# Attention by pairs of key tiles, with identity matmuls in its tail, in an eight-core cross-attention and feed-forward kernel

## Chip, cores and metric

The kernel runs on the 8 cores of one Trainium2 chip. Each core computes one of the 8 batch elements; the cores exchange nothing. The metric is the device time in microseconds (us) of the slowest core. TensorE does matmuls, VectorE and ScalarE copy and transform, GpSimd helps with weights and gathers, and SyncE issues most of the loads.

## What is computed

Shapes per batch element: x is 224 x 1024, the context 750 x 1024. All is float32.

```python
def layer(x, ctx, seg):                       # 16 heads of 128, rope part of 64
    q = layernorm(x)
    kv_c = ctx @ W_kvc                        # 750 x 256
    q_c = q @ W_dq                            # 224 x 384
    q_nope, q_rope = heads(q_c @ W_uq), rope(heads(q_c @ W_qr))
    k_nope, v, k_rope = heads(kv_c @ W_uk), heads(kv_c @ W_uv), rope(kv_c @ W_kr)
    scores = (q_nope @ k_nope.T + q_rope @ k_rope.T) / sqrt(192)
    good = (k_ids <= seg) & (k_ids >= seg - 8)     # a window of 9 keys for each query
    attn = softmax(where(good, scores, -1e30))
    x = x + (attn @ v) @ W_o
    bw = where(W >= 0, 1, -1) * mean(abs(W), row)  # 1024 x 1024
    return x + layernorm(x) @ bw.T + bias
```

## The kernel before

W_uk is absorbed into the queries and W_uv is applied after the attention, so attention runs on the 256 compressed key columns. The 224 queries are cut into 32 groups of 7 queries, and two groups make a **tile** (NT = 16 tiles). For each tile GpSimd has gathered 128 rows of the key table from DRAM into `gathered_split` (`G`): 64 key slots for each of the two groups. Numbers are kept precise by splitting each operand into a high part (rounded by ScalarE) and a low part (the rest, by VectorE), so that one product is three matmuls (`three`, L986 to L988).

The work of tile t in the attention goes over four engines:

- TensorE, `keys_t` (L1090, L1093): 5 matmuls turn the gathered keys into PSUM banks 0 and 1. ScalarE, `keys_high` (L503, L504), copies them to SBUF in two instructions, VectorE, `keys_low` (L798), makes the low part of the rope keys.
- TensorE, `score` (L1165, L1172, L986 to L988): 10 matmuls into PSUM bank 2. ScalarE, `scores_copy` (L555), copies them in two instructions. TensorE, `turn` (L1186), transposes them.
- After two tiles (BT = 2) the softmax of the pair: VectorE `softmax_max` (L864, L866), ScalarE `exp` (L546), VectorE `softmax_norm` (L874, L876, L878).
- TensorE, `probs_t` (L1194), turns the probabilities back; ScalarE, `probs_high` (L565), and VectorE, `probs_low` (L884), split them with two instructions each, one for each group.
- TensorE, `weighted` (L986 to L988): 6 matmuls, probabilities times the values. ScalarE, `sums_high` (L570), and VectorE, `sums_low` (L890), split the sums.

The order on each engine is written out by hand and each engine runs it strictly in that order. In iteration t TensorE does `keys_t(t+1)`, `turn(t-1)`, `score(t)`, `probs_t(t-4)` and `weighted(t-5)` (LAG = 5). So `weighted` reads a tile whose low probabilities VectorE made in the iteration before. After the last tile the remaining probabilities and sums are worked off (the **tail**).

Then come three stages whose code the change leaves alone: the **value stage** (`value`, L986 to L988 on `split,w_high`, 96 matmuls), which waits for the last `sums_low`; the output projection (L1245, L1246, 32 loads of W_o, each into a slot that an earlier weight has to have left: SyncE waits for `w_used`); and the second layernorm with the feed-forward matmuls (L1275, L1278, L1283). TensorE's order runs through all of them. GpSimd makes low parts of the weights (L352), during the first half of the attention those of W_uv.

## Time and profile before

| | us |
|---|---|
| median of 3 runs (228.1 to 229.46) | 228.44 |
| profiled execution, its own time | 226.73 |
| its span, the slowest core (core 2) | 224.9 |
| spans of the 8 cores | 217.0 to 224.9 |
| TensorE busy, core 2 | 199.4 (89%) |
| VectorE, ScalarE, GpSimd busy, core 2 | 135.7, 120.3, 83.6 |

The span runs from the first to the last instruction of a core. Between it and the execution's own time lie 1.83 us. "Granted clock" is the share of full TensorE clock that the chip granted, 1.0 is 2.4 GHz and 0.5 is 1.2 GHz. In the profile, L numbers are lines of the kernel above, `ps` is PSUM, and a mean can hide instructions that overlap: a matmul is shown with its whole latency, though the next one starts before it ends.

### The profile page before, as it was taken

What the parts mean: (1) busy time and instruction counts of PE and PEld (TensorE: products, weight loads), DVE (VectorE), ACT (ScalarE), POOL (GpSimd) and SP (SyncE); (2) the same over time, 40 slices, a digit from 0 to 9 for tenths busy, and PEclk for the clock granted to TensorE, in tenths of its full rate; (3) what the DMA queues carried; (4) which work ended last, traced back from release to release, by engine and by line L of the source; (5) the groups of instructions that cost most, each with busy time, mean ns of one, the idle gap of its engine ahead of it and who ended that gap; (6) DMA issues with size and microseconds to landing.
All of it is one profiled execution on the core that took longest, in us unless ns stands there. A gap on an engine that the chain in (4) does not pass through costs nothing.

```text
span 224.9 us, 3836 instructions; the slowest of 8 cores (217.0 to 224.9 us)
## 1 busy us (share of the span) xinstructions
PE 199.4 (89%) x1312; PEld 185.8 (83%) x1312; DVE 135.7 (60%) x318; ACT 120.3 (53%) x287; POOL 83.6 (37%) x86
## 2 busy tenths in 40 slices
PE   0499999999999999889999976799999999797993
PEld 0388887999999998779989975799998889695993
DVE  0001678543987768547777787436532559967585
ACT  0221324713675567668888876237669754703360
POOL 9801111106575573599910000004424454901312
PEclk9999999999999999999999996569999999999999
DMA  6999953466999998350342535035899999300004
GB/s 99 291 308 311 328 192 108 123 219 182 270 298 298 302 274 323 105 182 1 98 103 93 180 93 172 17 93 144 238 313 298 325 315 381 142 0 3 0 10 157
DMA packets 20617, 41.55 MB, mean 185 GB/s; under 512 B 2456, under 2 KB 8327, under 8 KB 20598
## 3 DMA queue, kind: packets, MB, share of 16 engines
q1 hardware_dynamic: 16746, 33.23, 47.1%
q0 software_dynamic: 1280, 5.24, 7.4%
q10 hardware_dynamic: 2572, 2.83, 4.2%
q8 instruction: 11, 0.18, 0.3%
q14 instruction: 8, 0.07, 0.1%
HBM read 38.46 MB, written 2.84 MB: 184 GB/s over the span
## 4 chain that ended last, share of the span: by engine, by line
PE 48%; DVE 20%; DMA 17%; ACT 6%; issue 6%; POOL 3%; ACTq 0%; POOLq 0%
PE ps L1043 9%; DMA w_raw<-in_wo 6%; PE ps L1111 6%; PE ps L1245 5%; PE ps L986 4%; PE ps L988 4%; PE ps L1074 4%; PE ps L987 4%; DMA w_raw<-in_uk 4%; DMA split_f<-in_ctx 4%; DMA gathered_split<-key_table,idx 3%; DVE probs_t L884 3%; PE ps L1246 2%; PE ps L1283 2%; DVE split L890 2%
## 5 line engine op out<-in xcount | busy, mean ns | idle before, releaser
L352 POOL TENSOR_TENSOR w_low<-w_raw,w_high 128x512 fp32r<-128x512 f32 x32 | 43.0, 1348 | 80.0 <-ACT w_high L431 79.3
L1245 PE MATMUL ps<-heads_split,w_high 128*128 128x448 f32 x128 | 41.2, 378 | 2.5 <-DVE w_low L637 1.6
L431 ACT ACTIVATE w_high<-w_raw 128x512 fp32r<-128x512 f32 x40 | 25.0, 629 | 19.2 <-DMA w_raw<-in_wo 11.3
L1246 PE MATMUL ps<-heads_split,w_low 128*128 128x224 f32 x128 | 34.0, 266 | 0.0
L1043 PE MATMUL ps<-split_f 128*125 128x256 f32 x96 | 25.9, 412 | 8.8 <-DMA split_f<-in_ctx 8.8
L1245 PEld LDWEIGHTS ps<-heads_split,w_high 128*128 128x128 f32 x128 | 24.0, 188 | 5.8 <-DVE w_low L637 1.9
L1111 PE MATMUL ps<-parts,w_raw 128*128 128x224 f32 x144 | 28.6, 353 | 0.0
L1043 PEld LDWEIGHTS ps<-split_f 128*125 128x125 f32 x96 | 18.4, 204 | 11.5 <-DMA split_f<-in_ctx 8.8
L1111 PEld LDWEIGHTS ps<-parts,w_raw 128*128 128x128 f32 x144 | 26.6, 190 | 0.1
L637 DVE TENSOR_TENSOR w_low<-w_raw,w_high 128x512 fp32r<-128x512 f32 x16 | 15.6, 979 | 16.0 <-ACT w_high L431 15.9
L1246 PEld LDWEIGHTS ps<-heads_split,w_low 128*128 128x128 f32 x128 | 24.4, 191 | 0.0
L377 POOL DMA_INDIRECT gathered_split<-key_table,idx x16 | 15.4, 961 | 3.9 <-issue 3.2
L1283 PE MATMUL ps<-gathered_split,split 128*128 128x224 f32 x128 | 15.1, 277 | 1.2 <-ACT gathered_split L438 1.0
L1283 PEld LDWEIGHTS ps<-gathered_split,split 128*128 128x128 f32 x128 | 14.6, 192 | 1.7 <-issue 1.3
L1172 PE MATMUL ps<-split,parts_split 128*128 128x224 f32 x96 | 14.8, 288 | 0.3 <-DVE split L845 0.3
L373 POOL TENSOR_TENSOR gathered<-parts 125x64 f32<-125x64 f32 x12 | 3.6, 319 | 28.4 <-DVE parts L758 28.4
L768 DVE TENSOR_TENSOR gathered_split<-ps,gathered_split 125x256 fp32r<-125x256 f32 x6 | 2.5, 425 | 18.2 <-ACT gathered_split L473 18.2
L884 DVE TENSOR_TENSOR probs_t<-ps,probs_t 64x112 fp32r<-64x112 f32 x32 | 8.7, 271 | 7.0 <-ACT probs_t L565 6.7
L1172 PEld LDWEIGHTS ps<-split,parts_split 128*128 128x128 f32 x96 | 12.1, 192 | 0.6 <-DVE split L845 0.5
L986 PE MATMUL ps<-probs_t,gathered_split 128*128 128x224 f32 x32 | 10.9, 339 | 1.8 <-DVE probs_t L884 1.8
L986 PE MATMUL ps<-split,w_high 128*128 128x224 f32 x32 | 10.3, 323 | 1.4 <-DVE split L890 1.4
L890 DVE TENSOR_TENSOR split<-ps,split 128x448 fp32r<-128x448 f32 x16 | 9.9, 624 | 2.0 <-ACT split L570 1.6
(162 smaller groups left out, 478.9 us busy)
## 6 DMA issues: line engine op xcount, KB each, us to landing
w_raw<-in_wo SPq DMA_DIRECT2D x32, 256.0 KB
gathered<-in_ffn SPq DMA_DIRECT2D x8, 512.0 KB, 3.8
split_f<-in_ff SPq DMA_DIRECT2D x8, 512.0 KB, 6.9
w_raw<-in_uq SPq DMA_DIRECT2D x16, 192.0 KB
split_f<-in_ctx SPq DMA_DIRECT2D x5, 500.0 KB, 12.0
w_raw<-in_uk SPq DMA_DIRECT2D x8, 256.0 KB
w_raw<-in_uv SPq DMA_DIRECT2D x8, 256.0 KB
w_raw<-in_dq SPq DMA_DIRECT2D x6, 256.0 KB
```

The costliest lines, as they stand in the source:

```text
L352: pool.tensor_tensor(WLO[:, u % NW, 0:WIDTH[u]], WRAW[:, u % NW, 0:WIDTH[u]], WHI[:, u % NW, 0:WIDTH[u]].bitcast(f32), ALU.subtract).then_ ...
L377: pool.indirect_dma_start(out=G[:, t, :].bitcast(f32), out_offset=None, in_=table, in_offset=bass.IndirectOffsetOnAxis(ap=IDX[:, t:t + 1], ...
L431: act.activation(WHI[:, u % NW, 0:WIDTH[u]], WRAW[:, u % NW, 0:WIDTH[u]], ACT.Copy).then_inc(S["w_hi_act"], 1)
L637: dve.tensor_tensor(WLO[:, u % NW, 0:WIDTH[u]], WRAW[:, u % NW, 0:WIDTH[u]], WHI[:, u % NW, 0:WIDTH[u]].bitcast(f32), ALU.subtract).then_i ...
L884: ins = dve.tensor_tensor(PT[half, t % PTR, 1, :, g, :], PS[half, pt_bank(t), 0:ROWS_S].rearrange("p (h q) -> p h q", q=QG), PT[half, t % ...
L986: pe.matmul(out_, whi, xhi, start=first, stop=False)
L1043: last = pe.matmul(PS[0:CK, 6 + e, 0:KVC], CTX[:, c, CK * k:CK * (k + 1)], KVW[:, k, :], start=(k == 0), stop=(k == KD - 1))
L1111: last = pe.matmul(dst, raw_tile(u, k), QCF[:, k, :], start=(k == 0), stop=(k == KC - 1))
L1172: pe.matmul(dst, KT[:, t % KTR, zk, w, :], queries, start=False, stop=False)
L1245: pe.matmul(out_, whi, x2, start=first, stop=False)
L1246: return pe.matmul(out_[:, 0:N], wlo, x2[:, 0:N], start=False, stop=final)
L1283: return pe.matmul(psn(ff_bank[m]), w, Y[:, k, z, :], start=(k == 0 and z == 0), stop=(k == KD - 1 and z == 1))
```

## The change

Everything is between the queries and the value stage, apart from two calls in front of the feed-forward matmuls.

- The order goes by pairs n (8 iterations instead of 16). LAG is now 2 pairs. In iteration n TensorE does `keys_t(2n+1)`, `turn(n-1)`, `score(2n)`, `probs_t(n-2)`, `keys_t(2n+2)`, `score(2n+1)` and then `weighted` of both tiles of pair n-2.
- `keys_high` is one instruction of 640 columns instead of 384 and 256. `scores_copy`, `probs_high` and `probs_low` are two instructions for a pair, twice as wide, instead of four. Each pair's scores lie in one PSUM bank, 2 or 4 by turns; the turned scores have bank 3, the turned probabilities bank 5.
- The counters for `s_copy`, `turn_mm`, `pt_mm`, `pt_hi` and `pt_lo` count pairs.
- `warm(count, bank)` is new: `count` matmuls of the identity with itself, 128 columns, whose result nobody reads. It is called with 5, 16, 10 and 10 in the tail, with 6 and 9 around the means of the second layernorm.

```diff
-LAG = 5
+LAG = 2
...
-                act.activation(KT[:, t % KTR, 0, :, :], PS[:, 0, 0:KW].rearrange("p (w n) -> p w n", w=1 + KV), ACT.Copy).then_inc(S["kt_hi"], 1)
-                act.activation(KT[:, t % KTR, 1, 1:1 + KV, :], PS[:, 1, 0:KVC].rearrange("p (w n) -> p w n", w=KV), ACT.Copy).then_inc(S["kt_kv_lo"], 1)
+                act.activation(KT[:, t % KTR, 0:1 + 2 * KV, :], TURNED_KEYS, ACT.Copy).then_inc(S["kt_hi"], 1)
...
-                    ins = act.activation(ST[half, t % 2, :], PS[half, 2, ROWS_S * g:ROWS_S * (g + 1)], ACT.Copy)
+                    scores = PS[half, s_bank(n), 0:BT * GPT * ROWS_S].rearrange("p (i g n) -> p i g n", i=BT, g=GPT)
+                    ins = act.activation(ST[half, n % 2, :, :], scores[:, :, g, :], ACT.Copy)
...
-            for t in range(NT - 1):
-                n, i = t // BT - 1, t % BT
-                keys_low(t + 1)
-                if n >= 0 and i == BT - 1:
-                    softmax_norm(n)
-                if n >= 0 and i == 0:
-                    softmax_max(n)
-                if t >= LAG - 1:
-                    probs_low(t - LAG + 1)
-                if t >= LAG:
-                    sums_low(t - LAG)
+            for n in range(NB):
+                if n:
+                    softmax_max(n - 1)
+                keys_low(BT * n + 1)
+                if n:
+                    softmax_norm(n - 1)
+                if n >= LAG:
+                    probs_low(n - LAG)
+                if n < NB - 1:
+                    keys_low(BT * n + 2)
+                if n >= LAG:
+                    for t in range(BT * (n - LAG), BT * (n - LAG + 1)):
+                        sums_low(t)
...
+            def warm(count, bank):
+
+                for _ in range(count):
+                    pe.matmul(PS[:, bank, 0:128], IDENT_R[:, :], IDENT_R[:, :], start=True, stop=True)
...
-            for t in range(NT):
-                if t + 1 < NT:
-                    keys_t(t + 1)
-                if t:
-                    turn(t - 1)
-                score(t)
-                if t >= LAG - 1:
-                    probs_t(t - LAG + 1)
-                if t == NT - 1:
-                    turn(t)
-                if t >= LAG:
-                    weighted(t - LAG)
+            for n in range(NB):
+                keys_t(BT * n + 1)
+                if n:
+                    turn(n - 1)
+                score(BT * n)
+                if n >= LAG:
+                    probs_t(n - LAG)
+                if n < NB - 1:
+                    keys_t(BT * n + 2)
+                score(BT * n + 1)
+                if n >= LAG:
+                    for t in range(BT * (n - LAG), BT * (n - LAG + 1)):
+                        weighted(t)
+            probs_t(NB - 2)
+            warm(5, 0)
+            turn(NB - 1)
+            for t in range(NT - 2 * BT, NT - BT):
+                weighted(t)
+            warm(16, 0)
+            probs_t(NB - 1)
+            warm(10, 0)
+            for t in range(NT - BT, NT):
+                weighted(t)
+            warm(10, 2)
...
             pe.wait_ge(S["x_add"], 1)
+            warm(6, 7)
             pe.wait_ge(S["x_chain"], 4)
```

VectorE in the middle of the attention, before: one pair of tiles. L884 writes the low probabilities, L890 the low sums, L798 the low keys, L864 and L866 are `softmax_max`, L874 to L878 `softmax_norm`.

```order
L884 TENSOR_TENSOR probs_t<-ps,probs_t 64x16x7
L890 TENSOR_TENSOR split<-ps,split 128x2x224 [waits cs_hi]
L798 TENSOR_TENSOR parts_split<-ps,parts_split 128x128 [waits kt_hi]
L864 TENSOR_REDUCE stat<-ps 112x4 [waits turn_mm,pt_mm]
L866 TENSOR_TENSOR parts<-ps,stat 112x256 [waits sm_max]
L884 TENSOR_TENSOR probs_t<-ps,probs_t 64x16x7 [waits pt_hi]
L884 TENSOR_TENSOR probs_t<-ps,probs_t 64x16x7
L890 TENSOR_TENSOR split<-ps,split 128x2x224 [waits cs_hi]
L798 TENSOR_TENSOR parts_split<-ps,parts_split 128x128 [waits kt_hi]
L874 TENSOR_REDUCE stat<-parts 112x4 [waits sm_exp]
L876 RECIPROCAL stat<-stat 112x4 [waits sm_sum]
L878 TENSOR_TENSOR parts<-parts,stat 112x256 [waits sm_rec]
```

The same place of the changed kernel, where L882 writes the low probabilities, L888 the low sums, L795 the low keys, and L861 to L875 are the softmax:

```order
L888 TENSOR_TENSOR split<-ps,split 128x2x224 [waits cs_hi] x2
L861 TENSOR_REDUCE stat<-ps 112x4 [waits turn_mm,pt_mm]
L863 TENSOR_TENSOR parts<-ps,stat 112x256 [waits sm_max]
L795 TENSOR_TENSOR parts_split<-ps,parts_split 128x128 [waits kt_hi]
L871 TENSOR_REDUCE stat<-parts 112x4 [waits sm_exp]
L873 RECIPROCAL stat<-stat 112x4 [waits sm_sum]
L875 TENSOR_TENSOR parts<-parts,stat 112x256 [waits sm_rec]
L882 TENSOR_TENSOR probs_t<-ps,probs_t 64x2x16x7 [waits pt_hi]
L882 TENSOR_TENSOR probs_t<-ps,probs_t 64x2x16x7
L795 TENSOR_TENSOR parts_split<-ps,parts_split 128x128 [waits kt_hi]
```

Both `sums_low` now stand in front of `softmax_max`, and the low probabilities behind `softmax_norm`, once for the pair.

TensorE in the middle of the attention, before: `probs_t`, `weighted`, and the next tile's keys.

```order
L1194 MATMUL ps<-consts,parts 128x112 [waits pt_lo,sm_norm]
L986 MATMUL ps<-probs_t,gathered_split 128x224 [waits cs_lo,pt_lo]
L987 MATMUL ps<-probs_t,gathered_split 128x224
L988 MATMUL ps<-probs_t,gathered_split 128x224
L986 MATMUL ps<-probs_t,gathered_split 128x224
L987 MATMUL ps<-probs_t,gathered_split 128x224
L988 MATMUL ps<-probs_t,gathered_split 128x224
L1090 MATMUL ps<-consts,gathered_split 128x128 [waits kt_kv_lo,kt_lo,g_dma10]
L1093 MATMUL ps<-ident_r,gathered_split 128x128 x4
L1186 MATMUL ps<-consts,parts 112x128 [waits sm_sub,s_copy]
```

And of the changed kernel, from `probs_t` (L1193) over keys (L1090, L1092) and scores (L1164, L1171, L982 to L984) to `weighted` of the same pair:

```order
L1193 MATMUL ps<-consts,parts 128x112 [waits pt_lo,sm_norm]
L1193 MATMUL ps<-consts,parts 128x112
L1090 MATMUL ps<-consts,gathered_split 128x128 [waits kt_lo,g_dma10]
L1092 MATMUL ps<-ident_r,gathered_split 128x128 x4
L1164 MATMUL ps<-query_onehot,mask 128x224 [waits kt_lo]
L1171 MATMUL ps<-split,parts_split 128x224 x6
L982 MATMUL ps<-heads_split,parts_split 128x224
L983 MATMUL ps<-heads_split,parts_split 128x224
L984 MATMUL ps<-heads_split,parts_split 128x224
L982 MATMUL ps<-probs_t,gathered_split 128x224 [waits cs_lo,pt_lo]
```

Between the turned probabilities and the matmuls that read them there is now one tile's keys and scores; before, `weighted` read probabilities that were turned one iteration earlier.

TensorE in the tail of the changed kernel, behind the matmuls of `weighted` of tile 13:

```order
L984 MATMUL ps<-probs_t,gathered_split 128x224
L989 MATMUL ps<-ident_r 128x128 x16
L1193 MATMUL ps<-consts,parts 128x112 [waits pt_lo,sm_norm]
L1193 MATMUL ps<-consts,parts 128x112
L989 MATMUL ps<-ident_r 128x128 x10
L982 MATMUL ps<-probs_t,gathered_split 128x224 [waits pt_lo]
```

The 16 identity matmuls stand ahead of the last pair's `probs_t`, the 10 behind it; they have no wait of their own.

## Rows read from the trace of the kernel before

**Rows 1.** Page, slices of 5.6 us: granted clock of core 2, tenths

```profile
PEclk9999999999999999999999996569999999999999
```

**Rows 2.** Cores: span, mean granted clock

```profile
core 2: 224.9 us, clock 0.970
core 7: 220.4 us, clock 0.985
```

**Rows 3.** Line L1165 (first matmul of a score), core 2, then core 7: ns, starts

```profile
L1165 PE MATMUL ps<-query_onehot,mask x16: 259/259/271, 90.9 to 130.5; 128*128 128x224 bf16 x16
...
L1165 PE MATMUL ps<-query_onehot,mask x16: 259/259/410, 93.1 to 132.1; 128*128 128x224 bf16 x16
```

**Rows 4.** Line L986, value stage, core 2, then core 7

```profile
L986 PE MATMUL ps<-split,w_high x32: 275/286/527, 144.2 to 157.9; 128*128 128x224 f32 x32
...
L986 PE MATMUL ps<-split,w_high x32: 273/283/357, 143.8 to 155.0; 128*128 128x224 f32 x32
```

**Rows 5.** Line L1245, output projection, core 2, then core 7

```profile
L1245 PE MATMUL ps<-heads_split,w_high x128: 365/375/475, 158.2 to 202.0; 128*128 128x448 f32 x128
...
L1245 PE MATMUL ps<-heads_split,w_high x128: 365/375/470, 155.4 to 197.4; 128*128 128x448 f32 x128
```

**Rows 6.** Windows, core 2, tail: busy PE, PEld, DVE, ACT, POOL, clock, DMA

```profile
136.20:144.20 8.00, 5.57 (x27) 4.99 (x26) 5.40 (x13) 3.59 (x9) 0.00 (x0) 0.51 0.43 133
```

**Rows 7.** Timeline, TensorE, core 2: start, length, instructions

```profile
105.42 0.64 PE L1093 MATMUL ps<-ident_r,gathered_split 128*128 128x128 f32 x4
...
106.02 0.26 PE L1165 MATMUL ps<-query_onehot,mask 128*128 128x224 bf16 x1
...
107.13 0.26 PE L1194 MATMUL ps<-consts,parts 112*128 112x112 f32 x1
...
107.94 0.64 PE L1093 MATMUL ps<-ident_r,gathered_split 128*128 128x128 f32 x4
...
127.80 0.64 PE L1093 MATMUL ps<-ident_r,gathered_split 128*128 128x128 f32 x4
```

**Rows 8.** Timeline, VectorE, ScalarE and GpSimd, core 2

```profile
109.77 1.29 POOL L352 TENSOR_TENSOR w_low<-w_raw,w_high 128x512 fp32r<-128x512 f32 x1
...
110.58 0.41 DVE L874 TENSOR_REDUCE stat<-parts 112x4 f32<-112x256 f32 x1
...
111.23 0.66 DVE L878 TENSOR_TENSOR parts<-parts,stat 112x256 f32<-112x256 f32 x1
...
111.81 0.55 DVE L884 TENSOR_TENSOR probs_t<-ps,probs_t 64x112 fp32r<-64x112 f32 x2
...
112.39 0.62 DVE L890 TENSOR_TENSOR split<-ps,split 128x448 fp32r<-128x448 f32 x1
...
113.13 0.41 DVE L864 TENSOR_REDUCE stat<-ps 112x4 f32<-112x256 f32 x1
...
113.58 0.42 DVE L866 TENSOR_TENSOR parts<-ps,stat 112x256 f32<-112x256 f32 x1
...
114.04 0.42 ACT L546 ACTIVATE parts<-parts 112x256 f32<-112x256 f32 x1 [0.78 <-DVE parts L866]
...
117.06 0.43 DVE L878 TENSOR_TENSOR parts<-parts,stat 112x256 f32<-112x256 f32 x1
```

**Rows 9.** Groups by form, core 2, 105 to 130 us: busy, mean ns

```profile
L503 ACT ACTIVATE parts_split<-ps 128x384 fp32r<-128x384 f32 x9 | 4.4, 486 | 0.0
```

**Rows 10.** Lines L607 (core 2) and L919 (core 7): ns min/median/max

```profile
L607 ACT ACTIVATE heads_split<-ps x16: 337/357/359, 145.8 to 158.4; 128x224 fp32r<-128x224 f32 x16
...
L919 DVE TENSOR_TENSOR heads_split<-ps,heads_split x16: 380/391/392, 145.2 to 156.0; 128x224 fp32r<-128x224 f32 x16
```

**Rows 11.** Timeline, core 2: from a `weighted` to its `sums_high`

```profile
133.06 0.28 PE L988 MATMUL ps<-probs_t,gathered_split 128*128 128x224 f32 x1
133.38 0.54 ACT L570 ACTIVATE split<-ps 128x448 fp32r<-128x448 f32 x1 [0.52 <-PE ps L988]
```

**Rows 12.** Timeline, core 2: means and first feed-forward matmuls

```profile
203.86 1.02 PE L1278 MATMUL ps<-x_sb,consts 128*128 128x224 f32 x4 [0.60 <-DVE x_sb L928]
205.88 0.79 PE L1283 MATMUL ps<-gathered_split,split 128*128 128x224 f32 x5 [0.99 <-ACT gathered_split L438]
```

More of the change, by code:

```diff
@@ L575, in magnitude @@
                 act.activation(FFR[:, m, :], FFR[:, m, :], ACT.Abs, accum_out=ALPHA[:, m:m + 1]).then_inc(S["alpha_abs"], 1)
[L577 to L593 removed]
+            for n in range(NB):
+                keys_high(BT * n + 1)
+                if n:
+                    exp(n - 1)
+                if n >= LAG:
+                    probs_high(n - LAG)
+                if n < NB - 1:
+                    keys_high(BT * n + 2)
+                scores_copy(n)
+                if n >= LAG:
+                    for t in range(BT * (n - LAG), BT * (n - LAG + 1)):
+                        sums_high(t)
+            probs_high(NB - 2)
             exp(NB - 1)
[L595 removed]
+            for t in range(NT - 2 * BT, NT - BT):
                 sums_high(t)
+            probs_high(NB - 1)
             for t in range(NT - BT, NT):
[L598 to L599 removed]
                 sums_high(t)
@@ L890, in sums_low @@
                 dve.tensor_tensor(CS[:, 1, :, t, :], ps2(pv_bank(t)), CS[:, 0, :, t, :].bitcast(f32), ALU.subtract).then_inc(S["cs_lo"], 1)
[L892 to L905 removed]
+            for n in range(NB):
[11 more added lines that the diff above has]
+                        sums_low(t)
+            probs_low(NB - 2)
             softmax_max(NB - 1)
[L907 to L909 removed]
             softmax_norm(NB - 1)
[L911 removed]
+            for t in range(NT - 2 * BT, NT - BT):
+                sums_low(t)
+            probs_low(NB - 1)
             for t in range(NT - BT, NT):
[L913 to L914 removed]
                 sums_low(t)
@@ L1171, in score @@
                         queries = QL[:, zq, w - 1, GPT * t:GPT * (t + 1), :, :].rearrange("p g h q -> p (g h q)")
-                        pe.matmul(dst, KT[:, t % KTR, zk, w, :], queries, start=False, stop=False)
+                        pe.matmul(dst, KT[:, t % KTR, (K_LO if zk else K_HI) + w - 1, :], queries, start=False, stop=False)
                 if t == 0:
```

145 lines of the change are left out of this document (60 added, 85 removed).

## The prediction, written before the changed kernel ran

> **What bounds the kernel now.** I read the list of cores first. The time is that of the slowest core, and core 2 ends at 224.9 us with a mean granted clock of 0.970, while core 7 ends at 220.4 [rows 2]. The slices of the page place the loss of clock on core 2 in slices 25 to 27, about 135 to 151 us [rows 1], and the window of the tail shows 0.51, which is the 1.2 GHz level [rows 6]. Then I looked at where the stages start on both cores. From the first to the last score takes 39.6 us on core 2 and 39.0 on core 7 [rows 3]. From the last score to the value stage takes 13.7 and 11.7 us [rows 3, 4], the value stage 14.0 and 11.6 [rows 4, 5]. So at the low level core 2 loses 2.0 us in the tail and 2.4 in the value stage, 4.4 together. From the first output matmul to the end are 66.7 us on core 2 and 65.0 on core 7 [rows 2, 5]: what is late by then stays late. Core 7, which starts the scores last and keeps the full clock in these stages, is the floor for a change that only rescues the clock: 220.4.
>
> Inside the loop, the timeline of TensorE shows one tile without a stall: from keys to the next tile's keys are 107.94 - 105.42 = 2.52 us, of which keys and turn take 0.60, the score 1.11, and probabilities with `weighted` 0.81 [rows 7]. A pair would need 5.04. But from 105.42 to 127.80 four pairs pass, 5.60 each [rows 7]. The rest are waits on VectorE and ScalarE.
>
> **Fewer, wider instructions.** A copy of 224 columns out of PSUM takes ScalarE 0.357, VectorE's subtraction of that width 0.391 [rows 10], and two of 112 columns take VectorE 0.55 [rows 8]. So `probs_low` costs 0.75 for a pair instead of 1.10 (bounds for the two wide ones: 0.55 if width were free, 0.78 by the 128-partition row; I take 0.75, as the second starts a little before the first ends). The keys' copy of 640 columns lies between 0.49, ScalarE's row for 384 [rows 9], and 0.87; by the slope between 0.357 at 224 and 0.486 at 384 it is 0.69. ScalarE then needs 2 x 0.69 for keys, four of 0.357 for scores and probabilities, 0.42 for exp and two of 0.54 for sums: 4.3 us a pair. That is below TensorE's 5.04 and buys nothing by itself, because ScalarE wasn't full either.
>
> **The new order.** What counts is the closed chain. In the changed kernel VectorE does both `sums_low` of a pair, then `softmax_max`, the keys, `softmax_norm`, `probs_low`; and `weighted` of both tiles waits for that `probs_low` in the same iteration. One turn of it: `weighted` of two tiles 1.40 (12 matmuls, a little over 0.11 each, and 0.07 after a wait). From the end of its issue to ScalarE 0.21 (0.32 from the start of the last matmul, less its own 0.11) [rows 11]. `sums_high` 0.55 and 0.04 to VectorE [rows 11]. The second `sums_low` 0.61; `softmax_max` from 113.13 to 114.00, 0.87; exp with its hand-overs 0.49; `softmax_norm` 0.65 to its last instruction and 0.43 for that one, 1.08 [rows 8]; `probs_low` 0.03 + 0.75; 0.04 to TensorE. Sum: 1.40 + 0.21 + 0.59 + 0.61 + 0.87 + 0.49 + 1.08 + 0.78 + 0.04 = 6.07 us a pair, against 5.60. TensorE's 5.04 fit inside, with two stalls: about 0.5 before the second keys, which wait for `keys_low` behind `softmax_max`, and 0.4 before `weighted`. While GpSimd works on weights, `softmax_norm`'s last instruction takes 0.66 instead of 0.43 [rows 8], which adds 0.23 to a pair there, in both kernels.
>
> The multiply with two SBUF inputs slows beside GpSimd. The Trainium skill (SBUF — State Buffer, SBUF: two separate sides) says that such a VectorE instruction and a GpSimd one lock each other out of a shared port pair for a whole instruction. The row agrees that there is a cost, 0.23 us, and does not show a whole instruction's wait.
>
> I walk the loop with these lengths from the first score. The first step (with its longer first score) takes 4.0 us to the keys of tile 3, the second, without probabilities, 4.65, the third, with the first `weighted`, 6.3: 14.9 at the keys of tile 7. Four turns of 6.07 and two times 0.23 for GpSimd's stretch give 39.7 at the keys of tile 15, and 2.6 more to the last score: 42.3 where core 7 had 39.0. **Loop: +3.3.**
>
> **The tail.** From the last score: it ends at 1.1, `weighted` of tiles 10 and 11 waits for `probs_low` until 2.1 and ends at 3.5. Pair 6 is turned behind it; ScalarE does the last sums until 4.3 and `probs_high` until 5.0, VectorE `probs_low` until 5.8, then `softmax_max` of pair 7 until 6.65, exp until 7.1, `softmax_norm` until 8.2. `weighted` of 12 and 13 runs from 5.8 to 7.2, the 16 identity matmuls behind it at 0.12 each ((0.64 - 0.28) / 3 [rows 7]; at least 0.05 if weights cost nothing) until about 9.0. So they hold `probs_t` of pair 7 back by 0.75, since `softmax_norm` is done at 8.2. Then 0.2 for it and 0.2 to ScalarE, 0.73, `probs_low` 0.78 until 10.85, `weighted` until 12.3, sums until 13.7, and the value stage at 13.8 against 11.7. **Tail: +2.1.** The 5 and both groups of 10 end before what follows them is ready: 1.2 us against waits of 1.2 to 1.8. The 6 stand in front of L1275, in the wait for VectorE's additions before L1278, the 9 (1.1 us) between L1278 and L1283; there the wait is 0.99 [rows 12], so they cost between 0 and 0.1.
>
> **The clock.** On core 2 TensorE was waiting for much of the 4 us before its clock fell. With identity matmuls the same stretch of the tail is filled better, but the 1.2 us before `weighted` of tile 12 stay empty. I take it that the full level holds there: +0 on core 7, and a gain of 4.4 on a core like core 2.
>
> **Sum.** On the latest core with full clock: 93.1 + 42.3 + 13.8 + 11.6 + 65.0 = 225.8 us of span. Core 2, rescued, ends earlier, since it starts the scores 2.2 earlier. Against 224.9 that is +0.9; with the 1.83 outside the span 227.6 against 226.73. The median of the runs is 228.44, 1.7 above the profiled execution, so the forecast is 228.44 + 0.9 = 229.3. The rescue of 4.4 and the longer attention of 5.4 meet.
>
> **The rivals.** (a) *The clock falls all the same.* The loop now leaves TensorE waiting 1.0 of 6.07 us instead of 0.56 of 5.60, and the tail keeps its wait of 1.2. If a late core falls to 1.2 GHz, the 4.4 come back: 229.3 + 4.4 = 233.7, or 231.5 if only one of tail and value stage runs low. It decides from one late core on, since the slowest core is the time. Against it speaks that six other cores went through the old tail at full clock.
> (b) *The loop keeps its 5.60 us a pair*, because the wider instructions or the hand-overs cost less than I put, or because VectorE catches up. Then the loop's +3.3 shrinks to the ramp's 1.0 or so, the tail's +2.1 to perhaps 1.2, and 228.44 - 4.5 + 2.2 gives about 226; at best 225. For it speaks that VectorE has 4.6 us of work in 6.07.
> (c) *TensorE becomes the bound* with 5.04 a pair, as the cut in instructions would have it: 4 x 0.56 less than core 7's loop, so about 228.44 - 4.5 - 2.2 = 221.7. Against it speaks the closed chain, which has 1.0 us more.
> (d) *GpSimd blocks VectorE's multiply for its own whole instruction*, 1.29 us [rows 8], in the three pairs under its work: 3 x (1.29 - 0.23) = 3.2 on top, 232.5. The pages' rule quoted above would do that. The row with 0.66 speaks against it.
>
> **How the numbers follow.** The forecast, with its own range 227.5 to 231, has 0.42; (a) 0.23; (b) 0.23; (c) 0.07; (d) 0.05. The range leaves out (c) and the ends of (a) and (b): 224.5 to 233.0. About 1% is what a measurement of this kernel can tell from no change, here 226.2 to 230.7. Faster takes (c) and nearly all of (b), 0.27; slower (a), (d) and the upper end of the forecast, 0.32; the same 0.41.
>
> **What would show it.** In the changed kernel's timeline the starts of the first keys matmul of odd tiles should lie 6.0 to 6.3 us apart from tile 7 on; first to last score 42 us; last score to value stage 13.8; `probs_t` of pair 7 should start right behind the 16 identity matmuls, without a wait. The list of cores should show clocks near 1.0 through the value stage and a slowest span near 226. Pairs of 5.6 or less would refute the chain; a span over 228 with a clock of 0.5 in the tail would be rival (a).

## The result and the profile after

The changed kernel takes 231.27 us (median of 20 runs) where the kernel before took 228.70 on the same chip: a ratio of 1.0119, with a 95% interval of 1.0072 to 1.0166. It is slower by 1.2%; the interval excludes no change, though it reaches down to 0.7%. The forecast was 229.3, "the same". The time lies in the whole range of 224.5 to 233.0, but 0.3 above the forecast's own 227.5 to 231. Ratios, here and below, compare only fast runs with fast runs of the kernel before on the same chip, so they are not the quotients of the medians in us, which are over all runs, and the profiled execution of the changed kernel counts as slow, its two dies being 1.1% apart. It took 232.39 us with a span of 230.6 on core 6. Its long projection, of which more below, shows in the profiled executions of the other kernels too. The list of cores of the kernel after, which answers to [rows 2]:

```profile
core 2: 224.3 us, clock 1.000
...
core 4: 229.1 us, clock 0.990
...
core 6: 230.6 us, clock 0.983
core 7: 223.7 us, clock 0.996
```

Core 2, the latest of before, has its clock back. The latest core is now another one. The first and last starts of the lines that open the stages, on core 2 and then on core 6 (nanoseconds shortest/median/longest, then the starts), answer to [rows 3, 4, 5]:

```profile
L1164 PE MATMUL ps<-query_onehot,mask x16: 256/264/271, 91.0 to 132.6; 128*128 128x224 bf16 x16
L982 PE MATMUL ps<-split,w_high x32: 276/284/353, 146.6 to 157.7; 128*128 128x224 f32 x32
L1247 PE MATMUL ps<-heads_split,w_high x128: 365/375/474, 158.1 to 201.4; 128*128 128x448 f32 x128
```

```profile
L1164 PE MATMUL ps<-query_onehot,mask x16: 256/264/273, 92.7 to 134.2; 128*128 128x224 bf16 x16
L982 PE MATMUL ps<-split,w_high x32: 276/284/353, 148.2 to 159.4; 128*128 128x224 f32 x32
L1247 PE MATMUL ps<-heads_split,w_high x128: 365/375/741, 159.7 to 207.7; 128*128 128x448 f32 x128
```

On core 2 the loop (first to last score) takes 132.6 - 91.0 = 41.6 us, the tail 14.0, the value stage 158.1 - 146.6 = 11.5, the projection 201.4 - 158.1 = 43.3. On core 6 the first three are the same, but its projection takes 48.0. Worked out in this way for all eight cores, and for all kernels of this study:

| kernel | loop | tail | value stage | projection | cores below full clock: tail or value / projection |
|---|---|---|---|---|---|
| before | 39.0 to 39.8 | 11.7 (two cores 13.5, 13.7) | 11.5 to 11.6 (two cores 14.0, 14.2) | 41.8 to 44.5 | 2 / 1 |
| after | 40.9 to 41.6 | 14.0 | 11.4 to 11.5 | 42.7 to 48.0 | 0 / 3 |

From the last output matmul to the end are 22.9 to 23.1 us on every core after, as on nearly all before. So the profile has three messages: the loop is 1.9 us longer and the tail 2.3; the clock of tail and value stage is full on all cores; and a place that the change does not touch, the projection, is now up to 48.0 us long, and below full clock on three cores.

The loop first. ScalarE and VectorE in the timeline of core 2, one pair of tiles, where L571 and L888 are the high and low sums, L861 and L863 `softmax_max`, L545 exp, L871 to L875 `softmax_norm`, L566 and L882 the turned probabilities, L503 and L795 the keys:

```profile
111.73 1.22 ACT L571 ACTIVATE split<-ps 128x448 fp32r<-128x448 f32 x2 [0.38 <-PE ps L984]
112.31 1.30 DVE L888 TENSOR_TENSOR split<-ps,split 128x448 fp32r<-128x448 f32 x2 [1.28 <-ACT split L571]
112.92 0.70 ACT L503 ACTIVATE parts_split<-ps 128x640 fp32r<-128x640 f32 x1
113.53 0.41 DVE L861 TENSOR_REDUCE stat<-ps 112x4 f32<-112x256 f32 x1
114.31 0.28 DVE L795 TENSOR_TENSOR parts_split<-ps,parts_split 128x128 fp32r<-128x128 f32 x1
114.43 0.42 ACT L545 ACTIVATE parts<-parts 112x256 f32<-112x256 f32 x1 [0.81 <-DVE parts L863]
114.74 0.30 PE L1090 MATMUL ps<-consts,gathered_split 128*128 128x128 f32 x1 [0.32 <-DVE parts_split L795]
114.88 0.42 DVE L871 TENSOR_REDUCE stat<-parts 112x4 f32<-112x256 f32 x1 [0.29 <-ACT parts L545]
115.55 0.43 DVE L875 TENSOR_TENSOR parts<-parts,stat 112x256 f32<-112x256 f32 x1
115.89 0.79 DVE L882 TENSOR_TENSOR probs_t<-ps,probs_t 64x224 fp32r<-64x224 f32 x2
116.73 0.38 PE L982 MATMUL ps<-probs_t,gathered_split 128*128 128x224 f32 x1 [0.17 <-DVE probs_t L882]
117.70 1.22 ACT L571 ACTIVATE split<-ps 128x448 fp32r<-128x448 f32 x2 [0.38 <-PE ps L984]
118.27 1.30 DVE L888 TENSOR_TENSOR split<-ps,split 128x448 fp32r<-128x448 f32 x2 [1.27 <-ACT split L571]
```

From one L888 to the next are 5.96 us, and the chain can be walked round: low sums to `softmax_max` 1.22, that to exp 0.90, exp to `softmax_norm` 0.45, that to `probs_low` 1.01, to `weighted` 0.84, to the high sums 0.97, to the low sums 0.57. TensorE waits twice, 0.32 before the second keys and 0.17 before `weighted`. VectorE waits 1.28 for the sums, and then has everything to do at once.

The tail on core 2, TensorE, to be read with [rows 6]; L989 are the identity matmuls, L1193 turns probabilities:

```profile
136.19 0.76 PE L989 MATMUL ps<-ident_r 128*128 128x128 f32 x5
138.33 0.37 PE L982 MATMUL ps<-probs_t,gathered_split 128*128 128x224 f32 x1 [1.15 <-DVE probs_t L882]
139.77 1.91 PE L989 MATMUL ps<-ident_r 128*128 128x128 f32 x16
141.51 0.38 PE L1193 MATMUL ps<-consts,parts 112*128 112x112 f32 x2
141.66 1.31 PE L989 MATMUL ps<-ident_r 128*128 128x128 f32 x10
143.57 0.37 PE L982 MATMUL ps<-probs_t,gathered_split 128*128 128x224 f32 x1 [0.60 <-DVE probs_t L882]
145.00 1.24 PE L989 MATMUL ps<-ident_r 128*128 128x128 f32 x10
```

The projection on core 6. L1247 is the output matmul, L634 the low part of a weight, L924 an addition to the residual, L934 the signs of the feed-forward weights:

```profile
189.94 2.20 DVE L924 TENSOR_TENSOR x_sb<-x_sb,ps 128x896 f32<-128x896 f32 x2
192.18 0.63 DVE L946 TENSOR_TENSOR gathered<-x_sb 128x448 f32<-128x448 f32 x1
192.72 1.76 DVE L934 TENSOR_SCALAR split<-split_f 128x1024 fp32r<-128x1024 f32 x1
194.41 2.35 DVE L634 TENSOR_TENSOR w_low<-w_raw,w_high 128x512 fp32r<-128x512 f32 x2
196.21 0.74 PE L1247 MATMUL ps<-heads_split,w_high 128*128 128x448 f32 x1 [3.27 <-DVE w_low L634]
```

VectorE does four things in its written order. The one that TensorE waits for, the first of the two L634, is the last of them. TensorE stands 3.27 us. Not all of that is order: this L634 takes 1.75 us by itself, beside a subtraction of GpSimd, where one without a neighbour takes 0.69. Behind the wait the granted clock is 0.50 from 196.2 to 199.0 us, the 1.2 GHz level: this matmul takes 0.74 us, against 0.47 for the first one after a wait at full clock.

### The profile page after: what moved, and what is told of

The parts are those of the page before. It is cut to its first block, busy times and chain, and to the rows that moved or that the text cites. A ratio compares the mean times of both kernels' runs of the same rounds, so it can differ in the third digit from the quotient of the medians.

```text
span 230.6 us, 3858 instructions; the slowest of 8 cores (223.7 to 230.6 us)
## 1 busy us (share of the span) xinstructions
PE 204.6 (89%) x1368; PEld 190.3 (83%) x1368; DVE 134.8 (58%) x302; ACT 114.6 (50%) x239; POOL 83.3 (36%) x86
## 4 chain that ended last, share of the span: by engine, by line
PE 52%; DVE 20%; DMA 13%; ACT 7%; issue 4%; POOL 1%; ACTq 0%; POOLq 0%
PE ps L1044 9%; PE ps L1247 8%; DMA w_raw<-in_uk 6%; PE ps L982 5%; PE ps L1110 5%; PE ps L1075 4%; PE ps L984 4%; PE ps L983 4%; PE ps L1248 4%; DMA split_f<-in_ctx 3%; DMA w_raw<-in_wo 3%; DVE probs_t L882 2%; PE ps L1288 2%; ACT split L571 2%; DVE parts L875 2%
## 5 line engine op out<-in xcount | busy, mean ns | idle before, releaser
L352 POOL TENSOR_TENSOR w_low<-w_raw,w_high 128x512 fp32r<-128x512 f32 x32 | 42.3, 1325 | 81.4 <-ACT w_high L431 80.7
L1247 PE MATMUL ps<-heads_split,w_high 128*128 128x448 f32 x128 | 44.1, 398 | 4.0 <-DVE w_low L634 3.6
L1248 PE MATMUL ps<-heads_split,w_low 128*128 128x224 f32 x128 | 35.2, 275 | 0.0
L431 ACT ACTIVATE w_high<-w_raw 128x512 fp32r<-128x512 f32 x40 | 25.0, 628 | 20.3 <-DMA w_raw<-in_wo 11.9
L1044 PE MATMUL ps<-split_f 128*125 128x256 f32 x96 | 26.5, 420 | 8.7 <-DMA split_f<-in_ctx 8.7
L1247 PEld LDWEIGHTS ps<-heads_split,w_high 128*128 128x128 f32 x128 | 25.6, 200 | 7.4 <-DVE w_low L634 4.1
L1044 PEld LDWEIGHTS ps<-split_f 128*125 128x125 f32 x96 | 18.9, 209 | 11.6 <-DMA split_f<-in_ctx 8.7
L1248 PEld LDWEIGHTS ps<-heads_split,w_low 128*128 128x128 f32 x128 | 25.9, 202 | 0.0
L634 DVE TENSOR_TENSOR w_low<-w_raw,w_high 128x512 fp32r<-128x512 f32 x16 | 14.0, 880 | 15.4 <-ACT w_high L431 15.0
L888 DVE TENSOR_TENSOR split<-ps,split 128x448 fp32r<-128x448 f32 x16 | 9.9, 624 | 9.9 <-ACT split L571 9.6
L1288 PEld LDWEIGHTS ps<-gathered_split,split 128*128 128x128 f32 x128 | 14.6, 192 | 0.6 <-POOL gathered_split L413 0.4
L1171 PE MATMUL ps<-split,parts_split 128*128 128x224 f32 x96 | 14.8, 288 | 0.0
L982 PE MATMUL ps<-probs_t,gathered_split 128*128 128x224 f32 x32 | 9.6, 299 | 4.3 <-DVE probs_t L882 4.3
L503 ACT ACTIVATE parts_split<-ps 128x640 fp32r<-128x640 f32 x16 | 11.3, 705 | 2.4 <-PE ps L1092 2.1
L1171 PEld LDWEIGHTS ps<-split,parts_split 128*128 128x128 f32 x96 | 12.1, 193 | 0.3 <-DVE split L842 0.2
L571 ACT ACTIVATE split<-ps 128x448 fp32r<-128x448 f32 x16 | 8.6, 544 | 6.6 <-PE ps L984 5.7
## 6 DMA issues: line engine op xcount, KB each, us to landing
w_raw<-in_dq SPq DMA_DIRECT2D x6, 256.0 KB, 13.4
```

What stands on the lines that cost most here:

```text
L352: pool.tensor_tensor(WLO[:, u % NW, 0:WIDTH[u]], WRAW[:, u % NW, 0:WIDTH[u]], WHI[:, u % NW, 0:WIDTH[u]].bitcast(f32), ALU.subtract).then_ ...
L431: act.activation(WHI[:, u % NW, 0:WIDTH[u]], WRAW[:, u % NW, 0:WIDTH[u]], ACT.Copy).then_inc(S["w_hi_act"], 1)
L571: act.activation(CS[:, 0, :, t, :], ps2(pv_bank(t)), ACT.Copy).then_inc(S["cs_hi"], 1)
L634: dve.tensor_tensor(WLO[:, u % NW, 0:WIDTH[u]], WRAW[:, u % NW, 0:WIDTH[u]], WHI[:, u % NW, 0:WIDTH[u]].bitcast(f32), ALU.subtract).then_i ...
L982: pe.matmul(out_, whi, xhi, start=first, stop=False)
L1044: last = pe.matmul(PS[0:CK, 6 + e, 0:KVC], CTX[:, c, CK * k:CK * (k + 1)], KVW[:, k, :], start=(k == 0), stop=(k == KD - 1))
```

## The experiments

Three causes are put to the test: T1, the pair is a closed chain of about 6 us through VectorE's order; T2, the identity matmuls keep the clock, and 16 of them are too many; T3 (formed after the result was known), the projection's wait for a low part is what costs the rest. The stages of each run, from its profiled execution:

| run | loop | tail | value stage | projection | us | ratio to before, interval |
|---|---|---|---|---|---|---|
| no identity matmuls | 40.7 to 41.6 | 14.8 to 14.9 | 13.1 to 14.3 | 41.6 to 43.5 | 233.6 | 1.0265 [1.0149, 1.0381] |
| before + identity matmuls | 39.1 to 39.9 | 11.7 to 11.8 | 11.4 to 11.5 | 43.5 to 47.3 | 226.52 | 0.9916 [0.9818, 1.0014] |
| probabilities first | 38.7 to 40.2 | 13.3 to 13.4 | 11.4 to 11.5 | 41.9 to 47.1 | 227.68 | 1.0072 [1.0015, 1.0128] |
| keys, probabilities first | 39.2 to 39.7 | 13.7 to 13.8 | 11.4 to 11.5 | 42.3 to 45.9 | 227.31 | 1.0042 [0.9983, 1.0102] |
| 8 for 16 | 40.9 to 41.8 | 13.3 to 13.4 | 11.4 to 11.5 | 42.1 to 49.2 | 229.62 | 1.0013 [0.9951, 1.0075] |
| narrow | 42.3 to 42.5 | 14.6 (one 15.8) | 11.4 to 11.6 | 42.0 to 47.6 | 232.42 | 1.0207 [1.0131, 1.0283] |
| low part first | 40.7 to 41.5 | 13.9 to 14.0 | 11.4 to 11.5 | 42.0 to 43.5 | 228.92 | 1.0066 [1.0017, 1.0115] |
| before + low part first | 39.1 to 39.5 | 11.7 (three 12.6 to 13.7) | 13.0 to 14.2 (one 11.4) | 41.6 to 44.2 | 226.45 | 0.9896 [0.9831, 0.9962] |
| before + both | 39.1 to 39.8 | 11.7 to 11.8 | 11.4 to 11.5 | 42.3 to 44.5 | 224.07 | 0.9855 [0.9780, 0.9929] |
| GpSimd late | 37.6 to 38.3 | 13.7 to 13.8 | 11.4 to 11.5 | 42.4 to 47.0 | 226.37 | 0.9920 [0.9877, 0.9963] |
| changed + three | 39.2 to 39.7 | 13.0 to 13.1 | 11.4 to 11.5 | 42.4 to 44.1 | 225.10 | 0.9850 [0.9790, 0.9909] |
| before + three | 38.3 to 39.8 | 11.9 | 11.4 to 11.6 | 42.2 to 44.6 | 224.94 | 0.9838 [0.9784, 0.9892] |

The intervals are wide: a core's start and its clock in the projection differ from run to run. With a full clock the other stages of kernels with the same code there repeat to 0.2 us in tail and value stage and to about 1 us in the loop. So verdicts on a mechanism rest on its stage, where the intervals overlap.

**The identity matmuls out.** The changed kernel with the loop of L989 taken out.

```diff
-                for _ in range(count):
-                    pe.matmul(PS[:, bank, 0:128], IDENT_R[:, :], IDENT_R[:, :], start=True, stop=True)
+                pass
```

> The changed kernel without any identity matmul, all else the same. Theory (the identity matmuls hold the clock in the tail and cost 0.7 us there): first to last score stays at 41.5 us, last score to value stage is 13.3 instead of 14.0 on cores with full clock, and at least one core of the profile shows a granted clock near 0.5 in the tail and a value stage of about 14 us instead of 11.5; time up by 1 to 3.5 us against the changed kernel, 232 to 235. Rival (the clock would hold without them): no core falls in the tail, and the time goes down by 0.7, to about 230.5.

Measured: 233.6 us. The list of cores of this kernel, and core 2 from the last score to the value stage, to be read with [rows 6]:

```profile
core 0: 228.5 us, clock 0.976
...
core 5: 227.9 us, clock 0.963
core 6: 224.8 us, clock 0.977
...
132.60:147.50 14.90, 9.14 (x53) 7.87 (x53) 8.72 (x20) 6.60 (x16) 0.00 (x0) 0.72 0.27 86
```

All eight cores drop: clock 0.70 to 0.78 in the tail, 0.78 to 0.86 in the value stage, where in the profile of the kernel before only two did. That is more than one execution's chance: in the runs that the ratios compare, 22 of 24 cores have a mean clock below 0.98 without identity matmuls, 97 of 320 in the kernel before, and 0 of 112 in the changed kernel. So TensorE's clock falls behind the waits of the changed tail on nearly every core, and the identity matmuls hold it up. Taking them out costs 0.8 to 0.9 us in the tail and 1.6 to 2.8 in the value stage. The interval of the time overlaps that of the changed kernel, so this rests on clock and stages.

**Identity matmuls in the kernel before.** Its loop and order untouched, 4, 6, 6 and 10 in the waits of its tail.

```diff
+            warm(4, 2)
             for n in range(NB - 2, NB):
...
+                warm(6, 2 if n == NB - 2 else 0)
                 for t in range(BT * n, BT * (n + 1)):
                     weighted(t)
+            warm(10, 0)
```

> The kernel before with identity matmuls in its tail's waits alone (4 and 6 ahead of and behind the turning of pair 6, 6 behind that of pair 7, 10 ahead of the value stage). Theory (clock rescue is worth 4.4 us on a late core): no core falls in the tail or value stage, first to last score stays at 39 to 39.6 us, last score to value stage at 11.7, time about 224.5 to 226 where the kernel before has 228.5. Rival (the slowest core of most runs is slow for another cause, such as a clock that falls in the output projection): time within 1 us of the kernel before.

Measured: 226.52. The ratio is 0.8% less, but its interval reaches 1.0014, so the time alone does not tell it from no change. Tail and value stage are at full clock and shortest on all cores, as expected; but the projection takes 43.5 to 47.3, and is longer than the 41.8 to 44.5 of before. This was the sign that the loss of the changed kernel also had a place in the projection.

**The order in the loop.** Two runs: ScalarE's and VectorE's work on the probabilities of an earlier pair ahead of the softmax of the last one, and in the second run the keys ahead too. VectorE in the first:

```diff
                 if n:
                     softmax_max(n - 1)
                 keys_low(BT * n + 1)
-                if n:
-                    softmax_norm(n - 1)
                 if n >= LAG:
                     probs_low(n - LAG)
+                if n:
+                    softmax_norm(n - 1)
```

> The changed kernel with the low (and high) probabilities of pair n-2 ahead of softmax_norm (and exp) of pair n-1 on VectorE (and ScalarE); nothing else moves. Theory (the closed chain weighted, sums, softmax_max, exp, softmax_norm, probs_low sets 5.97 us a pair): norm leaves the chain, a pair takes 5.55 us (TensorE 5.04 and its 0.5 before the second keys), first to last score 39.2 to 39.6 us, time 2 us below the changed kernel. Rival (the loop is set by something else, such as ScalarE's or the hand-overs' number): a pair stays at 5.9 or more and the time at the changed kernel's 231.

In the second `keys_low` also stands ahead of `softmax_max`.

> As the run with probabilities first, and the low keys of the odd tile ahead of softmax_max. Theory: TensorE's wait before the second keys goes too, a pair takes 5.2 to 5.4 us, first to last score 37.5 to 38.3 us, last score to value stage stays near 14, time 3.5 to 4 us below the changed kernel, 227 to 228. Rival: a new wait takes its place (probs_low behind a softmax_max that starts later) and a pair stays at 5.5 or more, time 229 or more.

Measured: 227.68 and 227.31, the loop about 1.7 us shorter than with the change as it was (38.7 to 40.2 and 39.2 to 39.7, against 40.9 to 41.6). On core 3 of the second, keys of odd tiles start at 113.49, 118.93 and 124.38:

```profile
118.93 0.64 PE L1092 MATMUL ps<-ident_r,gathered_split 128*128 128x128 f32 x4
...
124.38 0.64 PE L1092 MATMUL ps<-ident_r,gathered_split 128*128 128x128 f32 x4
```

That is 5.45 a pair in place of 5.96. With nothing but the order changed the pair loses 0.5 us, so the order and not the work sets the pair (T1). The first run has the same 5.45 on its core 3 (L1090 at 110.50, 115.95 and 121.39). So the keys ahead of `softmax_max` gave the pair nothing, where 5.2 to 5.4 was expected. And in the second run the pair that ends at 113.49 takes 5.97, so the loop misses the expected 37.5 to 38.3. That led to the run on GpSimd below.

**8 identity matmuls for 16.**

```diff
-            warm(16, 0)
+            warm(8, 0)
```

> The changed kernel with 8 identity matmuls in place of the 16 that stand ahead of the turning of the last pair's probabilities. In the changed kernel those 16 take 1.91 us (139.77 to 141.68 on core 2), and the norm's last multiply, for which that turning waits, ends at 140.77. Theory (the matmuls outlast the wait that they fill): 8 end at about 140.7, the turning follows the multiply at once, the tail goes from 14.0 to 13.3 us, the clock stays at full speed there, and the time falls by 0.7, from about 231.0 on this chip to 230.3. Rival (the 16 are needed): the granted clock falls in tail and value stage on some cores, tail 14.8, value stage 13 to 14, time 233.

Measured: the tail is 13.3 to 13.4 on all cores and the clock there stays 1.00. The stage gives back the 0.6 to 0.7 that were expected. The time of the runs fell by more (ratio 1.0013 against 1.0119), with overlapping intervals, so the stage decides.

**What width alone is worth.** The order by pairs stays, the copies are tile by tile again.

```diff
-                    ins = act.activation(ST[half, n % 2, :, :], scores[:, :, g, :], ACT.Copy)
+                    for i in range(BT):
+                        ins = act.activation(ST[half, n % 2, i, :], scores[:, i, g, :], ACT.Copy)
```

and likewise in `probs_high` and `probs_low`.

> The changed kernel in its order by pairs, but with the copies of the scores, of the turned probabilities and their low parts made tile by tile: four instructions of half the width in place of two, three times per pair. The order and the identity matmuls stay. Theory (width saves what it seems to, and the loop is a closed chain through ScalarE and VectorE): each split pair of instructions costs about 0.1 to 0.15 us more, so a pair of tiles takes 6.3 us in place of 5.97, the loop 43.5 in place of 41.4, the time rises by about 2.3 to 233.3. Rival (the loop is bound by the order and by waits, and the width is hidden): pair 5.97, loop 41.4, time 231.0.

Measured: pairs of 6.11 and 6.09 us (core 3, keys at 114.75, 120.86, 126.95), loop 42.4, tail 14.6. `probs_low` takes 0.92 for four instead of 0.79 for two. Width is worth 0.14 us a pair, about 1.0 in the loop and 0.6 in the tail (on core 3 the tail is 15.8, with a granted clock of 0.89 there in spite of the identity matmuls): less than half of what was expected of the loop, as only what stands in the chain counts.

**The low part first.** One line outside the change.

```diff
                         dve.tensor_tensor(XSUM[:, 0:2, :], X[:, 0:2, :], X[:, 2:4, :], ALU.add).then_inc(S["x_chain"], 1)
+                        split(at("wo", unit + 1))
                 split(at("wo", unit))
                 signs(v)
```

> The changed kernel with one line more, outside the change: in the projection VectorE makes the low part of weight unit 25 before the signs of the sixth piece of the feed-forward weights, not after. In the changed kernel and in the kernel before TensorE waits 1.3 to 3.3 us for that low part. Theory (this wait is what lengthens the projection and lets the clock fall behind it): the wait becomes 1.5 us or less, the projection takes 41.5 to 42.5 us on all cores with a full clock (43 to 48 in the changed kernel), and the time falls from 231.0 to about 228.5. Rival (the projection is fed by the weights' transfers, and the wait only stands in for theirs): projection 43 to 48 as before, time 231.

Measured: 228.92. On core 3 of this kernel TensorE's wait is

```profile
193.16 0.47 PE L1248 MATMUL ps<-heads_split,w_high 128*128 128x448 f32 x1 [1.03 <-DVE w_low L634]
```

and the list of cores reads

```profile
core 0: 222.0 us, clock 0.996
...
core 3: 224.7 us, clock 0.998
```

The projection takes 42.0 to 43.5 on all cores, and none falls in it. The wait is at most 1.43 us, and 48.0 on core 6 of the changed kernel is what no core has any more. The ratio, 1.0066 [1.0017, 1.0115], overlaps the changed kernel's 1.0119 [1.0072, 1.0166], so that the median is about 2 us lower is not shown by the times alone. The rival, a projection bound by the weights' transfers, would have kept 43 to 48. In the kernel before the same line alone:

> The kernel before with nothing but the low part of weight unit 25 made ahead of the signs. Theory A (its last cores are those whose clock fell in tail and value stage, and there the projection had no wait to lose): they keep tail 13.7 and value stage 14, the projection goes from 42 to 43.8 down to 41.5 to 42.5 us, the time is 227.5, 0.8 below the kernel before (228.3), and the 4.2 us that the kernel with both edits gained come mostly from the pair of them. Theory B (the moved low part is worth its 2.4 us alone): 225.9.

Measured: 226.45. The time fell by about as much as the second theory said (ratio 1.0% less [0.4, 1.7]), but where the gain lies is not shown: in the profiled execution the projection is hardly shorter than before (41.6 to 44.2 against 41.8 to 44.5), and seven cores lost clock in tail or value stage. And both edits in the kernel before:

> The kernel before with identity matmuls in its tail (as in the run of the kernel before with identity matmuls alone, 226.5 us) and with the low part of weight unit 25 made before the signs. Theory: the loop stays 39 to 40, tail 11.7, value stage 11.5, and the projection, which with a full clock in the value stage took 43.5 to 47.3 us, takes 42 to 43; the time is about 224.5. Rival (projection bound by transfers): 226.5, as without the moved low part.

Measured: 224.07. Tail and value stage are at full clock on all cores: tail 11.7 to 11.8, value stage 11.5, projection without a fall. Over all profiled executions, a clock below full in the projection shows on 19 of 72 cores where the signs come first (nine kernels), and on 0 of 40 where the low part does (five kernels). The 19 cores had all waited 1.80 to 3.34 us for a low part of VectorE; seven others with waits of 1.89 to 3.34 kept their clock. So this wait is what lets the clock fall there (T3), though not each time. With the low part first it is at most 1.7 us.

**GpSimd out of the way.** In the run with keys and probabilities first, GpSimd's splits of W_uv start only when 8 tiles are weighted.

```diff
             for t in range(G_EARLY, NT):
                 gather(t)
+            pool.wait_ge(S["pv_mm"], 8)
             split(len(UNITS))
```

> The changed kernel with the keys' and the probabilities' instructions first, and with GpSimd's sixteen splits of the value weights (16 us in a row, at 96.7 to 112.8 on core 3 of that kernel) held back until 8 tiles are weighted. Theory (GpSimd's subtractions hold up VectorE's multiply of 256 columns, which took 0.95 to 1.07 us beside them and 0.42 without): the first pairs of tiles fall from 5.95 to 5.45 us with multiplies of 0.42, and the pairs under the moved splits rise to 5.95; the loop stays within 0.5 us of 39.5, and the tail, where the splits now end, may be 0 to 1 us longer; time 227.3 to 228.5. Rival (the slow first pairs have another cause, the start of the loop or the gathers): first pairs 5.95 and last 5.45 wherever the splits stand.

Measured: pairs of 5.45, 5.44, 5.45, 5.45 (core 3, keys at 101.31, 106.76, 112.20, 117.65, 123.10), loop 37.6 to 38.3, and the tail no longer than in the run without this edit: a gain of 1.6 us where none was expected, and beyond both intervals (0.9963 against 0.9983). GpSimd on core 3 of this kernel, and VectorE's multiply (L876) next to it:

```profile
125.55 0.42 DVE L876 TENSOR_TENSOR parts<-parts,stat 112x256 f32<-112x256 f32 x1
130.88 0.61 POOL L349 CAST w_high<-w_raw 128x512 fp32r<-128x512 f32 x1
130.99 0.79 DVE L876 TENSOR_TENSOR parts<-parts,stat 112x256 f32<-112x256 f32 x1
135.47 1.27 POOL L352 TENSOR_TENSOR w_low<-w_raw,w_high 128x512 fp32r<-128x512 f32 x1
136.07 0.95 DVE L876 TENSOR_TENSOR parts<-parts,stat 112x256 f32<-112x256 f32 x1
```

The cast ends at 131.49 and the multiply at 131.78; the subtraction at 136.74 and the multiply at 137.02. Each time the multiply ends 0.28 to 0.29 us behind GpSimd's instruction, however long that had still to run. In the run without this edit three multiplies of the loop took 1.00, 1.07 and 0.95 us; the last of them, with its neighbour on GpSimd:

```profile
109.33 1.30 POOL L352 TENSOR_TENSOR w_low<-w_raw,w_high 128x512 fp32r<-128x512 f32 x1
109.96 0.95 DVE L875 TENSOR_TENSOR parts<-parts,stat 112x256 f32<-112x256 f32 x1
```

What the three took over 0.42 adds up to 1.8 us, about the gain. Here the two lengthened ones lie in the tail, and what hides them there was not followed.

**Best of both.** Two runs add the edits up. The changed kernel with keys and probabilities first, 8 for 16, and the low part first:

> The changed kernel with the three edits together: in the loop the keys' and the probabilities' instructions ahead of the softmax's, 8 identity matmuls in place of 16, and the low part of weight unit 25 ahead of the signs. Theory (the three are worth what they were alone: loop 41.4 to 39.5, tail 13.8 to 13.1, projection 42 to 43.5 without a fall of the clock): about 225.0 on this chip, against 228.3 of the kernel before, and about 1 us above the kernel before with identity matmuls and the moved low part (224.1), since the tail stays 1.4 us longer. Rival (an earlier value stage meets the weights' transfers again): projection 44 to 46, time 227.

Measured: 225.10, where 225.0 was expected. The kernel before with identity matmuls, the low part first, and GpSimd late:

> The kernel before with identity matmuls in its tail, the moved low part, and GpSimd's sixteen splits of the value weights held back until 8 tiles are weighted. In the kernel before, on core 2, the multiply takes 0.85, 0.67 and 0.66 us beside those splits and 0.43 later, and its first pairs last 5.66 and 5.82 us, later ones 5.59. Theory (the lock costs the kernel before only the lengthened multiply, 0.2 to 0.4 us a pair in three pairs, and perhaps as much at the end): loop 38.5 to 39.0 in place of 39.1 to 39.8, tail 11.7 to 12.2, time 223.5 to 224.1. Rival (as in the changed kernel with the splits held back, where the loop fell by 1.6 us): loop 37.7, time 222.5.

Measured: 224.94, above the 223.5 to 224.1 expected; the loop is 38.3 to 38.4 on four cores and 39.0 to 39.8 on the others, the tail 11.9. GpSimd's delay is worth at most 1 us in this order, less than in the changed one, and shows nothing in the median next to 224.07 (the intervals overlap). Of the kernels that beat both, these two and the kernel before with two edits gain most, 1.5% [0.9, 2.1], 1.6% [1.1, 2.2] and 1.5% [0.7, 2.2], and nothing here tells the three apart.

## Why the prediction was right, and where not

**The pair of 6.07 us: right in its mechanism, 0.11 too long.** Its terms can be laid beside the walk above. `weighted`, high sums and both low sums: 2.81 forecast, 0.97 + 0.57 + 1.22 = 2.76 measured. `softmax_max` 0.87 and 0.90, exp 0.49 and 0.45, `softmax_norm` 1.08 and 1.01, `probs_low` with hand-over 0.82 and 0.84. The stalls, 0.5 and 0.4 forecast, are 0.32 and 0.17. The loop was put at 42.3 and takes 40.9 to 41.6; on core 2 the four pairs up to tile 15 take 23.9 us (L1090 at 106.24 and 130.10) where the forecast had 24.7 with GpSimd's 0.46. GpSimd's cost fell earlier, as 0.8 in the pair ahead of tile 7, of which more below; so the first steps took 15.2 where 14.9 was forecast. The order as cause is shown by the run with keys and probabilities first, and width as second by the narrow run. Rival (b), a pair that stays at 5.60, and (c), TensorE's 5.04, did not come. The sign set for the pairs, 6.0 to 6.3, was missed by 0.04.

**The tail of 13.8 us: right.** Measured 14.0. Its parts are near too: the waits before the two `weighted` are 1.15 and 0.60 beside the identity matmuls. The turning of pair 7 does start right behind the 16 identity matmuls, without a wait, at 141.51, where the multiply had ended at 140.77. The 0.75 forecast as their price is the 0.7 that 8 in place of 16 gave back.

**The clock: right, and rival (a) wrong.** The gain of 4.4 us on a core like core 2 is there; its tail and value stage take 14.0 and 11.5. Without the identity matmuls 22 of 24 cores of the changed kernel have a mean clock below 0.98, against 97 of 320 of the kernel before. (That six cores went through the old tail at full clock was one execution's number; in the run of the kernel before with the low part first, whose tail is the same, seven of eight lost clock in tail or value stage.) So they are not an extra in this change: its own waits need them. The Trainium skill (TensorE: Matmul & The Clock Gate, Part 1: The HAM clock gate) tells of a gate that halves the clock when TensorE is idle; the fall to the lower level behind waits (0.72 in the tail on core 2 of the run without them) agrees, and so does the full clock where identity matmuls fill them (1.00 on all eight cores after; one core of the narrow run, at 0.89, fell all the same).

**What failed: "From the first output matmul to the end are 66.7 us on core 2 and 65.0 on core 7 ... what is late by then stays late."** The sum took 65.0 from core 7 as a constant of the latest core. After, the cores with full clock need 65.6 to 67.8 (42.7 to 44.7 and 23.0), and the three with a fallen clock 68.6 to 70.9; the latest is one of these. So the term was 5.9 too small on core 6, and this makes the profiled span 230.6 where the sum gives 225.8: loop -0.8, tail +0.2, start of the scores -0.4, value stage -0.1, rest +5.9. The range of the cores before, 64.8 to 67.4, stood in the trace and should have been the term's range. And the wait for a low part in the projection was in the same trace, with the clock falling behind it on core 3 (the wait, then the window behind it with a granted clock of 0.60):

```profile
185.38 0.47 PE L1245 MATMUL ps<-heads_split,w_high 128*128 128x448 f32 x1 [1.97 <-DVE w_low L637]
...
185.40:188.00 2.60, 2.60 (x10) 2.40 (x11) 2.41 (x3) 0.85 (x2) 1.06 (x1) 0.60 0.43 158
```

One line of VectorE's order takes the fall away, as the five kernels with the low part first show. The sign that was set, a slowest span near 226, was missed; the span is over 228, but not by rival (a), since the clock in every tail is 1.00.

**Rival (d) was underrated.** The forecast priced GpSimd's influence at 0.23 a pair, because the multiply took 0.66 beside a subtraction of 1.29 [rows 8], and said that the row did not show a whole instruction's wait. The ends of the rows say otherwise. GpSimd and VectorE on core 2 of the kernel before, around that row:

```profile
110.99 0.62 POOL L349 CAST w_high<-w_raw 128x512 fp32r<-128x512 f32 x1
```

This cast ends at 111.61, and the multiply of [rows 8] at 111.23 + 0.66 = 111.89, again 0.28 behind. That is what a wait for the rest of a short instruction gives. In the changed kernel on core 2 the same costs nothing from tile 7 on, as the multiply at 109.58 starts 0.14 before a subtraction's end and the later ones run after GpSimd's last split, and 0.8 in an earlier pair:

```profile
102.48 1.28 POOL L352 TENSOR_TENSOR w_low<-w_raw,w_high 128x512 fp32r<-128x512 f32 x1
102.81 1.23 DVE L875 TENSOR_TENSOR parts<-parts,stat 112x256 f32<-112x256 f32 x1
```

That ends 0.28 behind the subtraction too. The rule quoted from the Trainium skill (SBUF — State Buffer, SBUF: two separate sides) agrees with every pair of rows here; what decides is when the multiply starts. The rival's 3.2 did not come, since the most that a multiply of the loop paid on core 2 was 0.8, once.

**The total.** Forecast +0.9, measured +2.6 at the medians. On core 2, loop, tail and value stage together took 67.3 us before and 67.1 after: the rescue and the longer attention do meet. What stands between is the projection, whose cost of 1 to 6 us falls on other cores from run to run; that it makes up the 1.7 of the medians fits the run with the low part first (228.92), but is not shown by it, as the intervals overlap. That 231.27 lies inside the whole range is partly luck: the range reached that far for (a) and (d), and it was the projection, a term without a range of its own, that used the room.

## What to carry to other kernels

Merging instructions into wider ones is worth only what of them stands in the chain that closes the loop, here 0.14 us of a pair, and the order that comes with it can cost more, here 0.5: walk the chain once round before and after. When a wait on TensorE is filled or a stage starts earlier, look at the next wait behind it, since a clock that has been kept up can fall there, and take a stage's length from all cores, not from the best. In an engine with a written order, put what another engine waits for ahead of what is only needed later.

## What was not expected of the hardware

VectorE's multiply with both inputs in SBUF ends 0.27 to 0.29 us behind the GpSimd instruction that ran when it started, a cast of 0.62 us as well as a subtraction of 1.28; it takes 0.42 alone and up to 1.23 in the rows here. VectorE's subtraction of 512 columns in the projection takes 0.69 alone and up to 1.75 beside GpSimd (core 6 after). Holding GpSimd back took 1.6 us from a loop of 39.5, though its splits touch no buffer of the loop. And a wait of 3.3 us in the projection let the clock fall on some cores and not on others with a wait as long (core 0 and core 1 of the kernel before with identity matmuls, both 3.34); which core falls stays open.
